# One instruction for the four source one-hots of an edge block, row sums for the count check, eight buffers

**Profiler page.** One profiled execution on the slowest core, in us unless ns is written; L12 is line 12 of the kernel. 1 busy time (PEld: TensorE's weight loads), 2 busy tenths in 40 slices (PEclk: granted clock), 3 DMA queues, 4 the chain that ended last, 5 costly groups with the idle time before them and its releaser, 6 DMA issues.

```text
span 11200.9 us, 159673 instructions
## 1 busy us (share of the span) xinstructions
PE 8675.0 (77%) x51313; PEld 4312.1 (38%) x51313; DVE 5129.7 (46%) x17441; ACT 1832.3 (16%) x2970; POOL 3427.2 (31%) x3526
## 2 busy tenths in 40 slices
PE   5777777777688999799999999999888745555553
PEld 5222222222354555433333333333333244444443
DVE  4999999999755444300000000000000145555555
ACT  0012333455300000011111011010000011111111
POOL 1111111100000000054545454543000077777774
PEclk6999999999789999899999999999999955555555
DMA  1022322344478999899999999999999933333334
GB/s 25 18 87 121 137 107 111 131 169 164 142 267 310 365 365 356 289 390 385 392 385 391 389 388 389 388 389 397 410 410 410 345 64 62 63 63 62 63 62 42
DMA packets 1500023, 2660.88 MB, mean 238 GB/s; under 512 B 567637, under 2 KB 949749, under 8 KB 1478583
## 3 DMA queue, kind: packets, MB, share of 16 engines
q1 hardware_dynamic: 1380535, 2467.16, 60.1%
q0 software_dynamic: 111680, 114.40, 5.2%
q10 hardware_dynamic: 7536, 76.01, 1.7%
HBM read 2330.11 MB, written 359.04 MB: 240 GB/s over the span
## 4 chain that ended last, share of the span: by engine, by line
SPq 35%; DVE 26%; PE 16%; POOL 14%; issue 7%; DMA 1%; POOLq 0%; ACT 0%; DVEq 0%; ACTq 0%
SPq L627 27%; DVE slots L1390 15%; POOL slots L763 14%; PE ps L1159 13%; SPq L616 7%; DVE slots L1387 5%; DVE slots L1388 4%; PE ps L1035 1%; PE ps L1169 1%; DMA slots<-W_d 0%; PE ps L1109 0%; DVE ST L1638 0%; DMA slots<-hv_d,JS 0%; SPq L533 0%; PE ps L1104 0%
## 5 line engine op out<-in xcount | busy, mean ns | idle before, releaser
L1159 PE MATMUL ps<-slots,F 128*49 128x448 f32 x13720 | 3197.2, 561 | 321.0 <-DMA slots<-W_d 320.3
L817 POOL DMA_INDIRECT coef_d<-work,IS x1568 | 1518.2, 968 | 3721.6 <-DVE work L1629 3269.2
L763 POOL DMA_INDIRECT slots<-hv_d,JS x1664 | 1623.5, 976 | 1710.9 <-DVE JS L1751 1204.5
L1390 DVE TENSOR_SCALAR slots<-side,slots 128x128 bf16<-128x128 bf16 x7374 | 1952.6, 347 | 0.0
L1159 PEld LDWEIGHTS ps<-slots,F 128*49 128x49 f32 x13720 | 1007.8, 127 | 2237.8 <-issue 2208.6
L1070 PE MATMUL ps<-slots 128*128 128x392 bf16 x7374 | 1653.5, 334 | 0.0
L1159 PE MATMUL ps<-slots 128*49 128x448 bf16 x14406 | 1389.0, 354 | 62.6 <-DVEq L1743 41.5
L1245 PE MATMUL ps<-slots 128*128 128x49 f32 x3328 | 757.5, 415 | 778.2 <-DVE slots L1775 778.2
L1068 PE MATMUL ps<-slots 128*128 128x392 bf16 x2458 | 836.2, 340 | 618.9 <-DVE slots L1390 571.9
L1638 DVE COPY ST<-ps 49x448 f32<-49x448 f32 x238 | 149.3, 627 | 2422.7 <-PE ps L1159 2415.5
L1245 PEld LDWEIGHTS ps<-slots 128*128 128x128 f32 x3328 | 724.9, 330 | 821.6 <-issue 821.6
(11 more groups left out here) (275 smaller groups left out, 6058.5 us busy)
## 6 DMA issues: line engine op xcount, KB each, us to landing
slots<-W_d SPq DMA_DIRECT2D x980, 1568.0 KB, 19.0
slots<-Cb_d SPq DMA_DIRECT2D x686, 784.0 KB, 6.6
W_d<-slots SPq DMA_DIRECT2D x56, 2744.0 KB, 8.0
Cb_d<-slots SPq DMA_DIRECT2D x56, 1372.0 KB, 12.3
coef_d<-TMP ACTq DMA_DIRECT2D x8, 5355.0 KB, 16.4
slots<-coef_d SPq DMA_DIRECT2D x208, 204.0 KB, 2.6
work<-ea_d SPq DMA_DIRECT2D x196, 160.0 KB, 15.5
ea_d<-in_edge_attr ACTq DMA_DIRECT2D x25, 1250.0 KB, 6.0
```

What stands on the lines that cost most here:

```text
L763: return g.indirect_dma_start(out=to, out_offset=None, in_=table, in_offset=bass.IndirectOffsetOnAxis(ap=index, axis=0))
L817: g.indirect_dma_start(out=coef_d[:, :], out_offset=bass.IndirectOffsetOnAxis(ap=IS[q][:, c:c + 1], axis=0), in_=CO[:, q, c, :], in_offset ...
L1159: ins = nc.tensor.matmul(part[h][o:o + D1, 0:HALF].rearrange("p (u n) -> p u n", u=UPH), FP[parity][:, m % 3, t, 0:D1] if bf16 else Fb[par ...
L1390: ins = v.tensor_scalar(OH_S[u][:, 1 + m, :], iota_b, cols[b][:, 1, c], cols[b][:, 2 + m, c], ALU.is_equal, ALU.mult)
```

**Starting point.**

- time, median of 3 runs: 11201.05 us (11200.25 to 11210.21)
- the profiled execution's own time: 11202.72 us
- its span in the profile: 11200.9 us
- TensorE busy: 8675.0 us (77%)
- VectorE busy: 5129.7 us (46%)
- ScalarE busy: 1832.3 us (16%)
- GpSimd busy: 3427.2 us (31%)
- chain of waits, the SP queue's loads at L627 and L616: 27% and 7%
- chain of waits, the one-hots at L1387, L1388 and L1390: 5%, 4% and 15%

**Computes.**

```python
agg = segment_sum(x[src], dst)                  # L0, two convolutions
m = segment_sum(w[:, None] * h[row], col)       # L1, five steps
agg = segment_sum(f[src] * edge_weight[:, None], dst)   # L2, ten steps
...
agg = segment_sum(gate * h[dst] * (cw * mj)[:, None], src)   # L3, once
```

**Modification.** The four source one-hots of a block are written by one scalar-tensor-tensor instruction over 4 x 128 elements: it compares the lane numbers, broadcast four times, with the block's source lane, and multiplies by four values of the block, each broadcast over 128 columns. These values are the three weight parts and, in a new sixth column, 1.0; the plain one-hot is now the last of the four. ScalarE's separate look at the finished counts goes; the copy that empties the count bank becomes a ReLU that also gives the sum of each row, and the largest of these sums is compared with 256 at the end. The one-hot buffers become eight instead of four and move to the tiles `B` and `F1`, which the look at the counts had written to.

```diff
-NB = 4
+NB = 8
...
-        OH_S = [carve(4 * P // 2, BF16, slots).rearrange("p (k n) -> p k n", k=4) for _ in range(NB)]
-        OH_D = [carve(WCOLS // 2, BF16, slots) for _ in range(NB)]
+        sums = carve(WINDOWS, of=slots)
...
-        cols = [carve(5 * P, of=slots).rearrange("p (k n) -> p k n", k=5) for _ in range(2)]
+        cols = [carve(6 * P, of=slots).rearrange("p (k n) -> p k n", k=6) for _ in range(2)]
...
+        in_B = B[:, :, :].rearrange("p t d -> p (t d)").bitcast(BF16)
+        in_F = Fb[1][:, :, :].rearrange("p t d -> p (t d)").bitcast(BF16)
+        OH_S = [in_B[:, n * 4 * P:(n + 1) * 4 * P].rearrange("p (k n) -> p k n", k=4) for n in range(NB)]
+        OH_D = [in_F[:, n * WCOLS:(n + 1) * WCOLS] for n in range(NB)]
+        THIRD, FIRST, SECOND, ONE = range(4)
...
-            def look_over(g):
-                act.wait_ge(s_evict, WPU * (g + 1))
-                if g:
-                    act.wait_ge(s_over, g)
...
-                    ins = act.activation(to, stageC[g % 2][:, t, :], ACT.Relu, bias=limit[:, :], accum_out=over[:, 2 * g + k:2 * g + k + 1])
-                ins.then_inc(s_over, 1)
...
-                    act.wait_ge(s_over, g - 1)
-                if wi == 2 and g >= 1:
-                    look_over(g - 1)
...
-                act.copy(stageC[g % 2][:, :, wi * WIN:(wi + 1) * WIN], two[1])
+                act.activation(stageC[g % 2][:, :, wi * WIN:(wi + 1) * WIN], two[1], ACT.Relu, accum_out=sums[:, w:w + 1])
...
-            look_over(MU - 1)
...
-                nc.tensor.matmul(oC, OH_S[u][:, 0, :], OH_D[u], **edge)
-                for m in range(3):
-                    ins = nc.tensor.matmul(oW, OH_S[u][:, 1 + m, :], OH_D[u], start=k == 0 and m == 0, stop=k == CAP[w] - 1 and m == 2)
+                nc.tensor.matmul(oC, OH_S[u][:, ONE, :], OH_D[u], **edge)
+                for m in (THIRD, FIRST, SECOND):
+                    ins = nc.tensor.matmul(oW, OH_S[u][:, m, :], OH_D[u], start=k == 0 and m == THIRD, stop=k == CAP[w] - 1 and m == SECOND)
...
-                v.tensor_scalar(OH_S[u][:, 0, :], iota_b, cols[b][:, 1, c], None, ALU.is_equal)
-                for m in range(3):
-                    ins = v.tensor_scalar(OH_S[u][:, 1 + m, :], iota_b, cols[b][:, 1, c], cols[b][:, 2 + m, c], ALU.is_equal, ALU.mult)
-                ins.then_inc(s_onehot, 1)
+                which = slice(THIRD, ONE + 1)
+                v.scalar_tensor_tensor(OH_S[u][:, which, :], iota_b.unsqueeze(1).to_broadcast([P, 4, P]), cols[b][:, 1, c],
+                                       cols[b][:, 2 + THIRD:3 + ONE, c].to_broadcast([P, 4, P]), ALU.is_equal, ALU.mult).then_inc(s_onehot, 1)
+
+            for c in cols:
+                v.memset(c[:, 2 + ONE, :], 1.0)
...
-            st.done(v.tensor_reduce(bad[:, 1:2], over[:, :], AX, ALU.max))
-            st.done(v.tensor_scalar(bad[:, 1:2], bad[:, 1:2], 0.0, None, ALU.is_gt))
+            st.done(v.tensor_reduce(bad[:, 1:2], sums, AX, ALU.max))
+            st.done(v.tensor_scalar(bad[:, 1:2], bad[:, 1:2], MAX_COUNT, None, ALU.is_gt))
```

More of the change, by code:

```diff
@@ L203, in gnn_kernel @@
         JS = [sb(f"JS{u}", [P, GRP], I32) for u in range(RING)]
-        over = sb("over", [P, 2 * MU])
-        limit = sb("limit", [P, 1])
         bad = sb("bad", [P, 2])
@@ L400, in gnn_kernel @@
         s_store = [sem(f"s_store{u}") for u in range(2)]
-        s_over = sem("s_over")
         s_slow_dve = sem("s_slow_dve")
@@ L757, in _ @@
             st.done(g.memset(ones_s, 1.0))
-            st.done(g.memset(limit[:, :], 1.0 - MAX_COUNT))
             st.done(g.tensor_copy(ident_bf[:, :], ident[:, :]))
@@ L897, in take_columns @@
                 act.copy(cols[b % 2][:, 0:3, :], bank[6 + b % 2][:, 0:3 * P].rearrange("p (k n) -> p k n", k=3)).then_inc(s_cols, 1)
-            def look_over(g):
-                act.wait_ge(s_evict, WPU * (g + 1))
-                if g:
-                    act.wait_ge(s_over, g)
-                for k, t in enumerate((slice(0, TILES // 2), slice(TILES // 2, TILES))):
-                    to = (B, Fb[1])[k][:, :, :].rearrange("p t d -> p (t d)").bitcast(BF16)[:, 0:(t.stop - t.start) * UNIT].rearrange("p (t n) -> p t n", n=UNIT)
-                    ins = act.activation(to, stageC[g % 2][:, t, :], ACT.Relu, bias=limit[:, :], accum_out=over[:, 2 * g + k:2 * g + k + 1])
-                ins.then_inc(s_over, 1)
             def evict(w):
@@ L1413, in _ @@
             v.tensor_copy(stab3[:, :, 2, :], stab).then_inc(s_stab, 1)
-            v.wait_ge(s_over, MU)
             v.wait_ge(s_evict, WINDOWS)
-            st.done(v.tensor_reduce(bad[:, 1:2], over[:, :], AX, ALU.max))
-            st.done(v.tensor_scalar(bad[:, 1:2], bad[:, 1:2], 0.0, None, ALU.is_gt))
+            st.done(v.tensor_reduce(bad[:, 1:2], sums, AX, ALU.max))
+            st.done(v.tensor_scalar(bad[:, 1:2], bad[:, 1:2], MAX_COUNT, None, ALU.is_gt))
             st.done(v.tensor_tensor(bad[:, 0:1], bad[:, 0:1], bad[:, 1:2], ALU.max))
```

**Predicted.** VectorE was taken to bound the one-hot build. Savings of 405 us over 2458 blocks and some 5 us for the last count check stood behind a forecast of 10785 us, between 10580 and 10900 us.

**After the run.** The edit saved 2.6% of the run time.

The changed kernel takes 10907.26 us (10906.66 to 10913.97), the kernel before 11201.68 us (11200.25 to 11210.21) beside it: a ratio of 0.9737, 95% interval 0.972 to 0.9754. That is 294 us faster, where 416 us were forecast; 10907 us lies just above the forecast range.

What follows compares the result with a forecast made beforehand.

Steps and rivals of the forecast that it cites:

- VectorE sets the pace of the build: In the one-hot build VectorE is the busiest engine; a block of 128 edges goes from 1.067 us to 0.90 us.
- the overlap: On VectorE in the build, consecutive instructions overlap by some 0.12 us, so the new 0.785 us instruction holds it 0.66 us.
- TensorE does not become the limit: In the build, TensorE's four matmuls of a block need some 0.7 us, below VectorE's 0.90 us a block.
- Over the 2458 blocks 0.165 us each is 405 us.: Across the build, VectorE's saving of 0.165 us on each of 2458 blocks shortens the kernel by 405 us.
- The last count check is worth some 5 us.: ScalarE's count checks are off the path, except the last one, whose removal saves some 5 us.
- Eight buffers bring little.: In the build, eight one-hot buffers bring little while VectorE is slower than TensorE; no size given.
- The strongest way to the other side: In the build, mixed bf16 and float32 broadcast operands make the new instruction take 1.18 us, a block 1.30 us; near 11770 us.

**Why the prediction was wrong.**

The direction and the pace of a block came out as forecast; the time missed the range by 7 us on the slow side, because a wait that the change itself causes was not in the sum.

- **VectorE sets the pace of the build, 1.067 us a block before, 0.90 us after.** Right: the mean is 1.065 us before and 0.895 us after, where no decoding comes between. That it fits so well is in part luck. The new instruction of 512 elements lasts 0.736 us, where about 0.785 us was forecast, and the next starts about 0.08 us before its end, where 0.12 us was forecast; the two errors cancel in the 0.66 us for which it holds VectorE. The rows that were read for the overlap give 0.14 us, not 0.12 us.
- **TensorE does not become the limit, as its four matmuls need 0.7 us.** Right: with the gathers of node rows moved ahead of the build, so that the edge records came in time, VectorE was busy for 398.8 of 400 us and TensorE for 360 us.
- **"Over the 2458 blocks 0.165 us each is 405 us."** This step failed. It took the whole saving of VectorE for a saving of the build, and left out, without a reason, GpSimd, whose gathers bring the edge records for each batch of 128 blocks. In the kernel before, GpSimd stood idle for about 120 us a batch, which looks like ample slack. The new instruction lets nearly no gather through while it is repeated: a gather of records went from 1.08 us to 8.83 us on average and to 84 us at the longest, GpSimd became full, and VectorE stood idle for 129 us in 19 waits for records, where the kernel before waited 6.3 us. These 123 us are the main cause of the gap between 416 us forecast and 294 us measured: VectorE's own saving was 418 us, and 295 us of it were left. Four runs show it, each beside the kernel before. With four compares in place of the one instruction and all else of the change kept, the gathers took 1.07 us and the kernel 0.9998 of before. With the gathers of node rows taken out of the build, so that a batch has 8 gathers and not 14, 4.9 us of the wait were left and the kernel was 419 us faster than before (0.9626), near the 416 us that were forecast. With VectorE pausing after every eighth block 5.7 us were left, and it was 383 us faster. And with only the second source of the instruction moved to PSUM, the gathers took 0.95 us and the kernel, in a single run, was 406 us faster.
- **The last count check is worth some 5 us.** Wrong, but small: from the last source one-hot to the end it is 8255.7 us before and 8255.0 us after. The trace of before has the last check ending on ScalarE at 2952.80 us, while VectorE was busy with the node table until 2954.66 us; nobody waited for it. The two terms of the sum, 405 us and 5 us, give 10791 us in any case; the last 6 us down to 10785 us had no term.
- **Eight buffers bring little.** Nothing in these runs speaks against it: with buffers, place and row sums new but the four compares kept, the time was that of before. No run has the new instruction with four buffers.
- **The strongest way to the other side was put in the wrong place.** It had the new instruction take 1.18 us. It took 0.736 us; the danger was what it does to another engine.

The compares of the kernel before filled VectorE just as much, with 399 of 400 us, and the gathers took 1.08 us all the same. So it is not how full VectorE is but where the new instruction reads its second source: with it in SBUF and the gathers of node rows moved ahead, VectorE was busy for 398.8 of 400 us and a gather took 14.75 us; with it in PSUM, VectorE was busy for 398.7 of 400 us and a gather took 0.95 us. The Trainium skill, in "SBUF — State Buffer", section "Who interferes with whom", says that a VectorE instruction with two SBUF inputs contends with a GpSimd instruction that reads SBUF, since its second input comes through a read interface that the two engines share. The trace agrees: 8.83 us a gather with the second source in SBUF, 0.95 us with it in PSUM, and nothing else changed but one more copy in 128 blocks. That the two engines meet at this interface is the page's explanation; the runs show only that the place of the second source decides. Why a gather gets no turn between two instructions of VectorE for up to 84 us, and why three or so pass at the start of each stretch, stays open.

**What to carry to other kernels.**

Before one instruction replaces several, look at what the other engines do in that stretch, also at one that is idle most of the time: GpSimd was busy for 46 of 400 us and became the limit. Here an instruction with two SBUF sources, repeated without a break, held GpSimd's gathers off for up to 84 us; with the small source in PSUM, the gathers of node rows moved ahead, or a break every eighth block, the gain of 294 us became 406, 419 and 383 us. These are the three things to try. And when a gain comes out smaller than the instruction's own rows promise, look first for a new line in the waits of the engine that was made faster.

**What the hardware showed that was not expected.**

- A stream of alternating compares and two-source instructions held GpSimd off until it ended, but for three or so gathers at its start, up to 84 us at a time, although a compare lasts only 0.32 us and a two-source instruction 0.74 us. One wait of VectorE for its own result, which shows as about 0.03 us of idle time (10 us over some 300 breaks), is enough to let several gathers through. Each such break costs 0.12 us of pace.
- The second source in PSUM, float32 and broadcast, cost the instruction nothing: 736 ns from either memory for 512 elements.
- The averages hid the pattern. A mean of 8.8 us a gather looks like a slow gather; the timeline has gathers of about 1 us and two to a batch that last until VectorE's stream breaks off, 26 and 83 us.
